# Zero rows in twelve pieces, a row table that opens the experts, and weights loaded piece by piece

## The edit

Three things change. In `attention0` the writes to the first 128 rows of each expert's region leave `later` and are issued as 12 pieces of four experts each (544 KB), one behind the loads of each of 12 steps. `block_tables` signals the row table before it works on the biases, and SyncE and all engines enter the experts on that signal; the block biases use another bank and another place. In `attention1` eight of the 16 pieces of the weights are issued before the last tile's output is made, each behind the last use of its place, and the other eight behind it in two rounds of four, where there were four rounds. The counts of rows at the end of the routing wait for an earlier step of it.

```diff
-def attention0(..., later=(), later_written=None):
+def attention0(..., later=(), spread=(), later_written=None):
...
             load(0, t + 2)
             if t + 3 < NT:
                 load_rows(t + 3)
+            if 0 <= t - 2 < len(spread):
+                into, source = spread[t - 2]
+                sp.dma_start(into, source).then_inc(later_written, 16)
...
# table_steps / block_tables
         rows(dve)
+        dve.sem_inc(tb.opened, 1)
         nc.vector.tensor_tensor(count[:, 4:6], ...)
...
-        nc.vector.tensor_copy(m.block_bias[:, :, :], ps[0][0:m.I, :]...)
+        nc.vector.tensor_copy(m.block_bias[:, :, :], ps[3][0:m.I, :]...)
...
# experts
     def enter(eng):
-        eng.wait_ge(opened, 1)
+        eng.wait_ge(entered.opened, 1)
         eng.wait_ge(entered.landed, SOON)
         eng.wait_ge(entered.later_written, entered.later_count)
...
     def _(dve):
-        dve.sem_inc(opened, 1)
         enter(dve)
...
# shared_expert; attention1's counts_final alike
             if g == NG - 1:
-                done(pe, rt.slots_ready, it, q)
+                rt.step_done(pe, it, q, 7)
                 tables_counts(pe)
...
# attention1
-    of_block = xa[0:m.E, ...]
+    of_block = xft[0:m.E, ...]
...
-        tdone(sp, pv_made, NG // 2 - 1, BODY - 1)
-        for n, (into, source) in enumerate(later):
-            sp.wait_ge(rt.tails_set, len(in_order) + 1 + n // 4)
+        def load_weights(n):
+            into, source = later[n]
             sp.dma_start(into, source).then_inc(later_written, 16)
+
+        use_done(sp, bank_made, 0, value_use((NG - 2) * GT + 1))
+        load_weights(0)
+        tdone(sp, s_made, 0, (NG - 1) * GT - 1)
+        for n in (2, 4, 5, 6, 7):
+            load_weights(n)
+        gdone(sp, q_apart_ready, 0, NG - 1)
+        load_weights(12)
+        use_done(sp, bank_made, 0, value_use((NG - 1) * GT + 1))
+        load_weights(1)
+        tdone(sp, pv_made, 0, NT - 1)
+        for i, n in enumerate((3, 8, 9, 10, 11, 13, 14, 15)):
+            sp.wait_ge(rt.tails_set, len(in_order) + 1 + i // 4)
+            load_weights(n)
...
# build_program
-        later += [(m.rows_in[0:m.E * m.CAP, :].rearrange("(e c) h -> c e h", c=m.CAP)[0:P],
-                   sb["zeros"][:, :].unsqueeze(1).to_broadcast([P, m.E, RW])) for m in (m0, m1)]
-        written = 16 * len(later)
+        ahead = 4
+        spread = [(m.rows_in[0:m.E * m.CAP, :].rearrange("(e c) h -> c e h", c=m.CAP)[0:P, e:e + ahead, :],
+                   sb["zeros"][:, :].unsqueeze(1).to_broadcast([P, ahead, RW])) for m in (m0, m1) for e in range(0, m.E, ahead)]
+        written = 16 * (len(later) + len(spread))
```

More of the change, by code:

```diff
@@ L155, in _, with attention0 @@
         nc.vector.tensor_copy(sb["b_dup"][:, :], ps[:, 1, :]).then_inc(fold.copied, 1)
-def attention0(stages, block, first, nc, ins, sb, scratch, fold, setup1, constants, later=(), later_written=None):
+def attention0(stages, block, first, nc, ins, sb, scratch, fold, setup1, constants, later=(), spread=(), later_written=None):
     TILE = 4
@@ L632, in __init__ @@
         self.dve_done = ph.sem("tables_steps")
-        self.landed = ph.sem("groups_landed")
+        self.landed, self.opened = ph.sem("groups_landed"), ph.sem("tables_opened")
 class Entered:
     def __init__(self, tb, later_written, later_count):
-        self.landed, self.later_written, self.later_count = tb.landed, later_written, later_count
+        self.landed, self.opened = tb.landed, tb.opened
+        self.later_written, self.later_count = later_written, later_count
 def table_products(nc, sb, m, tb, ps):
@@ L740, in _ @@
             for n in range(2):
-                last = nc.tensor.matmul(ps[0][0:m.I, u * 256:u * 256 + NB], tb.bias[:, u, :], tb.of_block[:, n, :],
+                last = nc.tensor.matmul(ps[3][0:m.I, u * 256:u * 256 + NB], tb.bias[:, u, :], tb.of_block[:, n, :],
                                         start=(n == 0), stop=(n == 1))
@@ L755, in _ @@
         dve.wait_ge(tb.bias_made, 1)
-        nc.vector.tensor_copy(m.block_bias[:, :, :], ps[0][0:m.I, :].rearrange("p (u n) -> p u n", u=2)[:, :, 0:NB])\
+        nc.vector.tensor_copy(m.block_bias[:, :, :], ps[3][0:m.I, :].rearrange("p (u n) -> p u n", u=2)[:, :, 0:NB])\
             .then_inc(tb.bias_made, 1)
@@ L788, in experts @@
     ps_y = ph.bank(4, 4).rearrange("p (i b) n -> p i b n", i=2)
-    opened = ph.sem("opened")
     passed = ph.sem("passed")
@@ L1526, in attention1 @@
     rt = Routing(ph, nc, sb, m, w["gate"], w["gate_b"])
-    of_block = xa[0:m.E, :, :].rearrange("p j h -> p (j h)")[:, 0:2 * m.NB].rearrange("p (i n) -> p i n", i=2)
+    of_block = xft[0:m.E, :, :].rearrange("p k n -> p (k n)")[:, 0:2 * m.NB].rearrange("p (i n) -> p i n", i=2)
     tb = Tables(ph, m, sb["bias1"], of_block)
@@ L2033, in counts_final @@
     def counts_final(pe):
-        gdone(pe, rt.slots_ready, NG // 2 - 1, 1)
+        rt.step_done(pe, NG // 2 - 1, 1, 7)
         gdone(pe, xft_ready, NG // 2 - 1, 1)
@@ L2298, in build_program @@
             last_residual, finished = attention0(stages, block, kept.used, nc, ins, sb, w_down1, fold, setup1, constants, later,
-                                                 later_loaded)
+                                                 spread, later_loaded)
             sent = (NG - SOON) * GT * RW
```

## The program it belongs to

```python
x = x + _L0_xattn_ref(_layernorm(x), ctx_2048, ...)          # 8 heads, attention over the 256 channels
x = x + _L0_ffn_ref(_layernorm(x), ...)                      # 16 experts, top 2, and a shared expert
x = x + _L1_xattn_ref(_layernorm(x), ctx_2048, mask, ...)    # 16 heads over 64 context rows
x = x + _L1_ffn_ref(_layernorm(x), ...)                      # 32 experts, top 4

def _L1_ffn_ref(hidden_states, gate_w, gate_b, w_gate, b_gate, w_up, b_up, w_down, b_down):
    logits = x @ gate_w.T + gate_b
    topk_logits, topk_idx = jax.lax.top_k(logits, K)
    topk_weight = jax.nn.softmax(topk_logits, axis=-1)
    ...                                                      # tokens sorted by expert
    gate = jax.lax.ragged_dot(xt, w_gate, group_sizes) + b_gate[gid]
    up = jax.lax.ragged_dot(xt, w_up, group_sizes) + b_up[gid]
    gate = jnp.minimum(gate, 7.0)
    up = jnp.clip(up, -7.0, 7.0)
    activated = (up + 1.0) * gate * jax.nn.sigmoid(1.702 * gate)
    outs = jax.lax.ragged_dot(activated, w_down, group_sizes) + b_down[gid]
    ...
    return jnp.sum(outs * topk_weight[..., None], axis=1)    # back in token order
```

## The kernel as it stood

| | before |
|---|---|
| median of 3 runs (lowest to highest) | 1693.52 us (1691.18 to 1694.71) |
| profiled execution, its own time | 1692.25 us |
| its span in the trace | 1690.5 us |
| mean granted TensorE clock | 0.955 |
| PE, DVE, ACT, POOL busy | 90%, 79%, 65%, 63% |
| chain that ended last | PE 63%, POOL 14%, issue 11%, DVE 6%, DMA 3% |

### Profiler output for the unedited kernel

One profiled execution on the slowest core, in us unless ns is written; L12 is line 12 of the kernel. 1 busy time (PEld: TensorE's weight loads), 2 busy tenths in 40 slices (PEclk: granted clock), 3 DMA queues, 4 the chain that ended last, 5 costly groups with the idle time before them and its releaser, 6 DMA issues.

```text
span 1690.5 us, 44259 instructions
## 1 busy us (share of the span) xinstructions
PE 1524.9 (90%) x14992; PEld 1235.5 (73%) x14992; DVE 1337.3 (79%) x2919; ACT 1103.7 (65%) x3515; POOL 1069.7 (63%) x1079
## 2 busy tenths in 40 slices
PE   7699999999999999998997996899988479999968
PEld 6588888888888888886665784465665369999956
DVE  5589899898989989898664455589888648888877
ACT  4588888888888888885332673656654147777720
POOL 4366766667666666765565575556778767666630
PEclk9799999999999999999999999899999579999979
DMA  8900000000000000000322665312222566555448
GB/s 238 289 17 21 21 21 16 17 20 21 21 20 12 21 21 20 21 9 26 132 80 84 187 216 174 109 43 79 80 80 81 214 229 199 180 173 168 149 159 346
DMA packets 105165, 169.56 MB, mean 100 GB/s; under 512 B 18783, under 2 KB 78628, under 8 KB 104560
## 3 DMA queue, kind: packets, MB, share of 16 engines
q1 hardware_dynamic: 79856, 108.71, 20.7%
q0 software_dynamic: 20736, 53.83, 8.4%
q10 hardware_dynamic: 4352, 4.20, 0.7%
HBM read 95.31 MB, written 75.76 MB: 101 GB/s over the span
## 4 chain that ended last, share of the span: by engine, by line
PE 63%; POOL 14%; issue 11%; DVE 6%; DMA 3%; SPq 1%; POOLq 0%; ACT 0%; DVEq 0%; ACTq 0%
PE layers_banks L322 14%; PE layers_banks L293 14%; PE layers_banks L308 9%; POOL l_by_token L995 7%; POOL l_rows_in L1172 4%; PE layers_banks L879 4%; PE layers_banks L1271 3%; PE layers_banks L276 3%; PE layers_banks L282 3%; PE layers_banks L890 3%; DMA l_rows_in<-layers_arena,l_routing_group_slots 2%; PE layers_banks L1284 2%; PE layers_banks L867 1%; PE layers_banks L2167 1%; PE layers_banks L1060 1%
## 5 line engine op out<-in xcount | busy, mean ns | idle before, releaser
L467 POOL TENSOR_TENSOR w_down<-w_down,layers_arena 128x1024 f32<-128x1024 f32 x256 | 483.9, 1896 | 254.8 <-DVE layers_arena L421 253.8
L388 ACT ACTIVATE w_down<-layers_banks,layers_arena 128x256 f32<-128x256 f32 x1024 | 469.8, 500 | 3.2 <-DVE layers_arena L415 3.1
L415 DVE TENSOR_REDUCE layers_arena<-layers_banks 128x4 f32<-128x1024 f32 x256 | 309.4, 1209 | 46.8 <-PE layers_banks L293 46.8
L426 DVE COPY w_down<-layers_banks 128x1024 f32<-128x1024 f32 x256 | 312.1, 1219 | 40.8 <-PE layers_banks L308 36.7
L995 POOL DMA_INDIRECT l_by_token<-layers_arena x240 | 239.8, 999 | 124.1 <-issue 92.0
L293 PE MATMUL layers_banks<-layers_arena 64*128 64x256 f32 x2048 | 281.3, 387 | 4.4 <-ACT w_down L388 3.7
L322 PE MATMUL layers_banks<-w_down,layers_arena 128*64 128x256 f32 x2048 | 250.7, 386 | 1.5 <-DVE w_down L426 1.3
L388 ACT ACTIVATION_READ_ACCUMULATOR w_down<-layers_banks,layers_arena 128x1 f32 x1024 | 240.1, 234 | 0.0
L1172 POOL DMA_INDIRECT l_rows_in<-layers_arena,l_routing_group_slots x192 | 190.9, 994 | 57.6 <-issue 43.0
L308 PEld LDWEIGHTS layers_banks<-ident,w_down 64*128 64x128 f32 x4096 | 169.9, 139 | 77.0 <-issue 71.2
L293 PEld LDWEIGHTS layers_banks<-layers_arena 64*128 64x128 f32 x2048 | 211.5, 190 | 7.1 <-issue 4.4
(11 more groups left out here) (242 smaller groups left out, 2594.6 us busy)
## 6 DMA issues: line engine op xcount, KB each, us to landing
layers_arena<-l_rows_in SPq DMA_DIRECT2D x240, 136.0 KB, 2.5
weights<-l_by_token SPq DMA_DIRECT2D x32, 512.0 KB, 9.3
l_rows_in<-zeros SPq DMA_DIRECT2D x2, 4352.0 KB
layers_arena<-in_ctx SPq DMA_DIRECT2D x64, 128.0 KB, 2.8
layers_arena<-l_by_token SPq DMA_DIRECT2D x32, 256.0 KB, 2.8
weights<-in_w_gu SPq DMA_DIRECT2D x16, 512.0 KB
l_rows_in<-zeros SPq DMA_DIRECT2D x2, 2176.0 KB
x_sb<-in_x SPq DMA_DIRECT2D x32, 128.0 KB, 2.6
```

The source lines that it names most:

```text
L388: last = nc.scalar.activation(prob[:, n % 4, c, :], ps_s[:, n % 2, c, :], ACT.Exp, bias=negmax[:, n % 2, c:c + 1], accum_out=sums[:, n % 2 ...
L415: nc.vector.tensor_reduce(negmax[:, n % 2, :], ps_s[:, n % 2, :, :], AX.X, ALU.max, negate=True).then_inc(max_ready, 1)
L426: nc.vector.tensor_copy(prob_t[:, n // 2 % 2, n % 2, :, :, :].rearrange("p k c (d s) -> p d (k c) s", d=2), ps_t[:, :, :, :].rearrange("p ...
L467: nc.gpsimd.tensor_tensor(prob[:, n % 4, :, :], prob[:, n % 4, :, :], rsum[:, n % 2, :].unsqueeze(2).to_broadcast([P, 4, A_N]), ALU.mult). ...
```

## A guess before measuring

The prediction took SyncE's queue at the start and the opening of the experts at the end of `attention1` to hold the kernel's end: 1693.5 - 14.9 - 2.4 - 3.9 + 2.5 = 1674.8 us; predicted 1675 us, between 1668 and 1682.

## Measured

Change in run time: -1.3%.

| | before | after |
|---|---|---|
| median (lowest to highest), 4 runs each | 1692.94 us (1691.18 to 1694.71) | 1670.32 us (1668.35 to 1672.18) |
| ratio, 95% interval | | 0.9866 (0.9849 to 0.9883) |
| profiled execution, its own time; span | 1692.25; 1690.5 us | 1672.18; 1670.4 us |
| mean granted TensorE clock | 0.955 | 0.963 |

What follows compares the result with a forecast made beforehand.

Steps and rivals of the forecast that it cites:

- the queue at the start: Start, SyncE's queue: 6.5 MB taken out empties it 19 us sooner, near 58 us; tile 2 lands near 60 us.
- the stall: Start: PE's standstill from 63.79 us, waiting for the context of tile 2, goes whole, 14.9 us.
- the slow batches behind it: Start: PE's first batches after its standstill return to their former durations, about 2.4 us gained.
- The row table's signal: End of `attention1`: experts open on the row table, not the biases; first rows fetched 3.9 us sooner.
- The cost of the early weights: In `attention1`: 2.5 MB of weights lengthen one or two scatter landings, 1 to 3.5 us, put at 2.5 us.
- The count of rows that waits for an earlier step: End of `attention1`: PE's earlier count is worth next to nothing, as DVE is busy until then.

## Review

### Why the prediction was right

The forecast was 1675 us, between 1668 and 1682; the kernel takes 1670.32 us for 1692.94 us before. Direction, place and mechanism were right. Of the gain, 18.7 us was forecast and 22.6 us measured, so that 3.9 us were missed.

**The main cause is the queue at the start.** Before, SyncE put nearly 5 MB of weights (4,881 KB by the trace, not 4 MB) and 13 MB of zero writes into its queue, and the context of tile 2 behind them. PE finished what it had at 63.8 us and stood still for 14.9 us. TensorE's granted clock was 1.00 until PE stopped, 0.74 over 64 to 68 us and 0.50 of full speed (1.2 GHz) from 68 us until PE went on. The first batches after it took 1.22, 0.85 and 1.71 us instead of 0.43, 0.43 and 0.86. With the zero writes alone spread over twelve tiles the kernel took 1671.87 us, 20.7 us less; with everything but that, 1689.2 us, 3.3 us less. With only a third of those bytes taken out (1685.65 us, 6.9 us less) the context was there 6.28 us sooner, where the bytes at the queue's 351 GB/s say 6.35 us. The Trainium skill, in "DMA: Bandwidth & Descriptors", section "Queues, rings and completion order", says that each DMA engine takes the descriptors of one queue in ring order; the traces agree, by the 6.28 us.

**The size of that term was right.** The prediction had 14.9 us for the stall and 2.4 us for the slow batches behind it, 17.3 us. With the traces laid over each other, matmul by matmul, the way from one before the stall to one behind it is 17.04 us shorter, in the changed kernel and in the one with the zeros alone. The queue was forecast to be empty near 58 us, and it was: there is no traffic from 60 to 64 us, and PE asks for tile 2 at 61.7 us. The margin is only some 4 us.

**The row table's signal: right.** The prediction took the 3.9 us between the row table and the biases' copy. The first rows' transposes come 3.99 us sooner, counted from the row table's products; in the kernel with the zero writes back in one go it is 3.98 us. The prediction said that the weights, which come sooner, would not hold this opening, and they do not. With all weights issued late they landed 1.0 us after the row table, and the signal was worth 3.36 us, so the early weights do have a use there, of about 0.6 us.

**The cost of the early weights: right in kind, its size not settled.** The prediction put 2.5 us on scatters that wait longer for their landings beside 2.5 MB of weights. Over the same stretch of work GpSimd waits 6.5 and 6.7 us for landings in the two kernels with early weights, and 3.2 to 3.8 us in the four without. That weights and scatters share engines is what the same page of the Trainium skill states in "Issuing engines are not separate DMA queues"; the trace is in line with it, by those waits. Not all of the 3 us reaches PE: the stretch in which the weights go out lost 0.6 and 2.9 us in two traces with early weights, against 0.1 us on average in three without, so about 1.7 us. Just before it, where the kernels do the same, the traces differ by more than that (see below). With the weights' order of before in the changed kernel it took 1668.93 us, 1.4 us less by the medians. The ranges overlap, so that this part of the change is a small loss or nothing.

**The step that was mis-sized.** The count of rows that waits for an earlier step was put at "next to nothing". At the end of `attention1` that is so. The change has the same earlier count at the end of the shared expert, which the prediction left out; there it brought 0.53 us in each of the traces of the three kernels that have it, and 0.00 us in the two without.

**What stays open.** By the profiled pair the kernel gained 20.1 us, by the medians 22.6 us, with an interval from about 19.8 to 25.6 us (0.9883 and 0.9849 of 1692.9 us). The terms give 17.0 + 4.0 + 0.5 - 1.7 = 19.8 us, and the last of them is uncertain. The rest, 2.8 us by the medians, is not tied to any part of the change. With the zeros alone it is 3.7 us of 20.7. The first 42 us differ between executions by up to 2.4 us: the one with a third of the zeros spread is 2.4 us ahead there, the changed kernel 2.1, the others 0.6 to 1.1. Before any early weight is issued, from 1060 to 1240 us, `attention1` of the changed kernel loses 1.95 us, and that of the kernel with a third of the zeros spread gains 2.09 us. Behind 1600 us three of the five traces (the changed kernel's and the four experiments') lose 1.1 to 1.3 us, that one among them, which has neither the signal nor the early weights. None of these was traced to a wait. As all traces are laid over one trace of before, what is odd in that one shows in all of them.

### What to carry to other kernels

A large transfer that nobody needs soon is not free because its time is hidden behind computation: what was issued behind it on the same queue arrived later here by its bytes over the queue's rate (6.28 us for 2.23 million bytes). Ask of each bulk write what stands behind it and when that is wanted, and put it behind the loads of a later step in pieces that fit into the queue's idle time. (Whether the pieces are needed, or one block behind the context of tile 2 would have done, no run shows.) When a signal opens the next stage, give it as soon as what that stage reads first is ready, and check which of the other conditions of the stage then comes last. Moving loads earlier for its sake can be paid for where an engine waits for small landings: here GpSimd's waits grew by about 3 us.

### What the runs showed of the hardware

With much standing in the queue, the issuing engine is held too. SyncE's issues before (start, us, what) and, in the second fence, after:

```profile
21.15 37.23 SPq L253 DMA_DIRECT2D l_rows_in<-zeros  x4
58.43 13.75 SPq L232 DMA_DIRECT2D layers_arena<-in_ctx  x2
...
82.47 1.25 SPq L232 DMA_DIRECT2D layers_arena<-in_ctx  x2
```

```profile
21.16 18.32 SPq L253 DMA_DIRECT2D l_rows_in<-zeros  x2
39.99 12.98 SPq L232 DMA_DIRECT2D layers_arena<-in_ctx  x2
...
63.45 1.25 SPq L232 DMA_DIRECT2D layers_arena<-in_ctx  x2
```

Two context loads of 128 KB are issued in 1.25 us when the writes are done, and in 13.75 us behind the zeros; the four zero writes took SyncE 37.23 us to issue, about as long as they take to move (13.4 million bytes at 351 GB/s are 38 us). The long issues are an early sign of the stall: they end at 72.2 us, and PE goes on at 78.66 us. In the changed kernel the issue still takes 12.98 us, but it ends at 53.0 us, before PE needs the tile.
